# Decay exponents of a gated delta network: from gate sums made once instead of a matmul per chunk, and one gate tile of the next pass made inside the last chunk

### Which function is being tuned?

```python
qkv = silu(causal_conv4(x @ W_qkv.T));  z = x @ W_z.T      # q, k l2-normalised, each used by 2 value heads
beta = sigmoid(x @ W_b.T)
g = -exp(A_log) * softplus(x @ W_a.T + dt_bias);  decay = exp(g)     # one number per token and head
def step(state, (q, k, v, b, d)):
    state = state * d
    delta = (v - k @ state) * b
    state = state + outer(k, delta)
    return state, q @ state
y = rmsnorm(o * silu(z)) * norm_w
x = x + y @ W_out.T
# then x += cross attention(ln(x), ctx), x += quantised ffn(ln(x))
```

### What was edited?

The sums of g that the exponents need no longer come from `exponents` in every pass. `prepare` makes two kinds of them once: `GBLK`, for each token the (negated) running sum of g within its block of 32, and `since`, for each block start i and each token t the negated sum from that start to t, which goes to DRAM as rows. In `delta_net` a pass loads its rows by four DMAs, each broadcast to 32 partitions. VectorE writes the larger of row and block sum into `E` (`bounded`), and ScalarE takes exp(-E + bias) one head at a time, 128x128, with the block sum as bias. `exponents` and `masked_gates` are gone, and the four "D" units of the PSUM order with them. The order of work is shifted as well: products "qk" before `merge_32`, the next pass's projections 2 and 3 earlier, and its first gate tile (`zf`, formerly the first item of a pass) between the steps of the last chunk.

```diff
 def prepare(...):
+            sp.dma_start(tables[:, :], consts[:, CONST_COLS:CONST_COLS + GATE_COLS]).then_inc(s_con, 16)
...
-            sp.wait_ge(s_store, 16 * B + 1)
+            for b in range(B):
+                sp.wait_ge(s_ec, b + 1)
+                sp.dma_start(rows_dram[:, b * G:(b + 1) * G, :].rearrange("i n (m t) -> (n m) i t", t=P),
+                             since[:, b, :].rearrange("p (i t) -> p i t", t=P)).then_inc(s_store, 16)
+            sp.wait_ge(s_store, 2 * 16 * B + 1)
...
-            for i, m in enumerate((C_LE, C_ONE, C_GT)):
-                pe.matmul(ps_g[i][:, :], con[:, m * P:(m + 1) * P],
-                          gates(GLOG), start=True, stop=True).then_inc(s_cum, 1)
+            for b in range(B):
+                if b >= 2:
+                    pe.wait_ge(s_ec, b - 1)
+                pe.matmul(ps_t[b % 2][:, :], flat_glog[:, b * P:(b + 1) * P], tables[:, G_ROWS * P:],
+                          start=True, stop=True).then_inc(s_cum, 1)
+            for i, table in enumerate((blocks, upto, every, after)):
+                pe.matmul(ps_g[i][:, :], table, flat_glog, start=True, stop=True).then_inc(s_cum, 1)
...
+            for b in range(B):
+                act.wait_ge(s_cum, b + 1)
+                act.activation(since[:, b, :], ps_t[b % 2][:, :], ACT.Copy, scale=-1.0).then_inc(s_ec, 1)
+            act.wait_ge(s_cum, B + 1)
+            act.activation(gates(GBLK), ps_g[0][:, :], ACT.Copy, scale=-1.0).then_inc(s_ec, 1)
...
 def delta_net(...):
         @block.sync
+            def rows_of_gates(i):
+                for k in range(P // BLK):
+                    sp.dma_start(since[k * BLK:(k + 1) * BLK, :, :, :].rearrange("p c h t -> p (c h t)"),
+                                 rows_dram[k, i].partition_broadcast(BLK)).then_inc(sem("since_in"), 16)
...
                 if i > 0:
+                    at(sp, "bounded", i - 1, 2, 2)
+                    rows_of_gates(i)
                     passed(i - 1, "pk", 3)
...
                 sp.dma_start(cw[:, i % 2, :, :].rearrange("p a n -> p (a n)"), convw[g]).then_inc(sem("cw_in"), 16)
+                if i == 0:
+                    rows_of_gates(0)
         @block.tensor
-            def exponents(it, c, first=False):
-                fill(pe, it, "D", c, first)
-                at(pe, "gle", it, NC, c + 1)
-                pe.matmul(slot("D", c)[:, :], cst(C_GT), gle[:, c % 2, :, :].rearrange("p h n -> p (h n)"),
-                          start=True, stop=True).then_inc(full("D"), 1)
...
             def body(it, par, last):
-                gate_z(it, 0)
                 gate_z(it, 1)
...
                 lower_32(it)
                 sums(it)
+                products(it, par, "qk", 0)
+                products(it, par, "qk", 1)
                 merge_32(it)
                 if not last:
                     projection(nxt, 0, every)
                 level_64(it, 0)
-                to_tokens(it, par, "tv", 3)
                 if not last:
                     projection(nxt, 1, every)
                 level_64(it, 1)
-                products(it, par, "qk", 0)
+                to_tokens(it, par, "tv", 3)
                 if not last:
                     to_tokens(nxt, par2, "tk", 0)
                 level_64(it, 2)
-                products(it, par, "qk", 1)
-                if not last:
-                    to_tokens(nxt, par2, "tk", 1)
                 solve(it, 0)
                 if not last:
-                    exponents(nxt, 0)
-                    exponents(nxt, 1)
+                    to_tokens(nxt, par2, "tk", 1)
+                if not last:
+                    projection(nxt, 2, front)
                 state_update(it, par, 0)
                 if not last:
-                    exponents(nxt, 2)
-                    exponents(nxt, 3)
+                    projection(nxt, 2, back)
                 within(it, 0)
...
-                    projection(nxt, 2, front)
+                    projection(nxt, 3, front)
...
-                    projection(nxt, 3, front)
+                    gate_z(nxt, 0, front)
                 from_state(it, par, 3, 1)
                 solve(it, 3)
                 if not last:
-                    projection(nxt, 3, back)
+                    gate_z(nxt, 0, back)
         @block.scalar
-            def exponential(it, c, first=False):
-                filled(act, it, "D", c)
-                act.activation(E[:, c, :, :].rearrange("p h n -> p (h n)"), slot("D", c)[:, :],
-                               ACT.Exp).then_inc(free("a", "D"), 1)
+            def exponential(it, par, c):
+                at(act, "cur", it, 1, 1)
+                at(act, "bounded", it, 2, c // 2 + 1)
+                for h in range(HG):
+                    last = act.activation(E[:, c, h, :], E[:, c, h, :], ACT.Exp, scale=-1.0,
+                                          bias=cur[:, par, GBLK, c, h:h + 1])
+                last.then_inc(sem("decays"), 1)
...
                 ins.then_inc(sem("Xm"), 1)
                 if not last:
+                    for c in range(2):
+                        exponential(nxt, par2, c)
                     last_tap(nxt, par2, 0)
                 at(act, "Xm", it, 1, 1)
                 at(act, "Y64_full", it, 2, 1)
                 act.activation(Yc[64:128, pair(0), :, :], ...)
                 if not last:
+                    exponential(nxt, par2, 2)
                     tanh_of_sum(nxt, 0)
+                    exponential(nxt, par2, 3)
                     last_tap(nxt, par2, 1)
                 at(act, "Y64_full", it, 2, 2)
         @block.vector
+            def bounded(it, par, c2, first=False):
+                if not first:
+                    was_read(dve, "v", it - 1, "qk", c2)
+                at(dve, "cur", it, 1, 1)
+                at(dve, "since_in", it, 16 * (P // BLK), 16 * (P // BLK))
+                dve.tensor_tensor(E[:, pair(c2), :, :], since[:, pair(c2), :, :],
+                                  cur[:, par, GBLK, pair(c2), :].unsqueeze(3).to_broadcast([P, 2, HG, P]), ALU.max)\
+                   .then_inc(sem("bounded"), 1)
...
                 rounded_weights(it)
+                attention(it, "qk", 0)
+                attention(it, "qk", 1)
                 if not last:
+                    for c2 in range(2):
+                        bounded(nxt, par2, c2)
                     conv(nxt, par2, 0)
-                values(it, par, 3)
-                if not last:
                     silu(nxt, par2, 0)
                     conv(nxt, par2, 1)
-                attention(it, "qk", 0)
+                values(it, par, 3)
                 if not last:
+                    key_rows(nxt, par2, 0)
                     silu(nxt, par2, 1)
-                    key_rows(nxt, par2, 0)
-                attention(it, "qk", 1)
-                if not last:
                     key_rows(nxt, par2, 1)
         @block.gpsimd
-            def masked_gates(it, par, c):
-                if c >= 2:
-                    filled(pool, it, "D", c - 2)
-                pool.tensor_tensor(gle[:, c % 2, :, :], le, per_head(cur[:, par, GLOG, c, :]), ALU.mult)\
-                    .then_inc(sem("gle"), 1)
```

More of the change, by code:

```diff
@@ L18 @@
 KINDS = 5
-BETA, GLOG, EG, EGC, EGCG = range(KINDS)
+BETA, GBLK, EG, EGC, EGCG = range(KINDS)
 BLK = 32
@@ L28 @@
 GELU_C = float(np.sqrt(2.0 / np.pi))
-C_ID, C_LE, C_GT, C_ONE, C_START = range(5)
-CONST_COLS = 4 * P + BLK * HALF
+C_ID, C_LE, C_ONE, C_START = range(4)
+CONST_COLS = 3 * P + BLK * HALF
+G_GT, G_BLK, G_ROWS = range(3)
+GATE_COLS = (2 + P // BLK) * P
 W1_UNITS = HIDDEN // P
 W2_ROWS = P * HID // HIDDEN
+PASSES = B * G
 UNIT_COLS = HID + P
@@ L50, in constants @@
     row, col = np.divmod(np.arange(BLK * HALF)[None, :], HALF)
-    tables = [p == t, p <= t, p > t, p >= 0 * t, row == 2 * col + p % 2]
+    tables = [p == t, p <= t, p >= 0 * t, row == 2 * col + p % 2, p > t, (p <= t) & (p // BLK == t // BLK)]
+    tables += [(p >= i * BLK) & (p <= t) for i in range(P // BLK)]
     return np.concatenate([np.asarray(a, np.float32) for a in tables], axis=1)
@@ L91, in prepare @@
         ps_ab = ctx.enter_context(nc.psum_tensor("ps_ab", [P, 512], F32))
-        ps_g = [ctx.enter_context(nc.psum_tensor(f"ps_g{i}", [P, 512], F32)) for i in range(3)]
+        ps_g = [ctx.enter_context(nc.psum_tensor(f"ps_g{i}", [P, 512], F32)) for i in range(4)]
+        glog = sb("glog", [P, B * G, NC * HG])
+        tables = sb("a_tables", [P, GATE_COLS])
+        since = sb("a_since", [P, B, 512])
         s_con, s_w, s_x = sem("a_con"), sem("a_w"), sem("a_x")
@@ L211, in _ @@
             pe.wait_ge(s_gate, B + 1)
-            for i, m in enumerate((C_LE, C_ONE, C_GT)):
-                pe.matmul(ps_g[i][:, :], con[:, m * P:(m + 1) * P],
-                          gates(GLOG), start=True, stop=True).then_inc(s_cum, 1)
+            pe.wait_ge(s_con, 32)
+            flat_glog = glog[:, :, :].rearrange("p n m -> p (n m)")
+            for b in range(B):
[3 more added lines that the diff above has]
```

(96 more changed lines are left out.)

29 lines of the change are left out of this document (13 added, 16 removed), and 8 rows, old and new, of the table BODY.

### What did one profiled run look like?

How to read it: one execution, slowest core, us unless ns; L and a number is a source line. 1 busy time by engine, 2 the same in 40 slices (tenths; PEclk the granted TensorE clock), 3 DMA queues, 4 the chain that set the end, 5 groups by cost and what they waited for, 6 DMA issues and landing times. The chain is left out here.

```text
span 3632.5 us, 64695 instructions
## 1 busy us (share of the span) xinstructions
PE 3452.5 (95%) x20328; PEld 2091.4 (58%) x20358; DVE 2213.2 (61%) x3984; ACT 1741.1 (48%) x4467; POOL 1674.0 (46%) x3100
## 2 busy tenths in 40 slices
PE   5899999999999999999999999999999999788997
PEld 4455566565666566665555555555666556555554
DVE  3555565555655566655555555555556555389987
ACT  2344444444444444444444444444444444366664
POOL 0455555555545455545455555555555555121221
PEclk9999999999999999999999999999999999899998
DMA  3211111112111111112111111121111111230000
GB/s 122 87 53 53 52 52 44 41 52 76 64 53 47 35 49 51 53 64 76 53 53 52 53 53 53 64 76 52 53 52 50 37 48 41 72 99 9 9 12 15
DMA packets 112329, 193.51 MB, mean 53 GB/s; under 512 B 54384, under 2 KB 54512, under 8 KB 101872
## 3 DMA queue, kind: packets, MB, share of 16 engines
q1 hardware_dynamic: 111984, 189.21, 15.4%
HBM read 172.39 MB, written 16.79 MB: 52 GB/s over the span
## 5 line engine op out<-in xcount | busy, mean ns | idle before, releaser
L502 PE MATMUL A<-xt,wqkv_sb 128*128 128x512 f32 x2048 | 995.8, 630 | 10.7 <-DMA cw<-in_convw 9.0
L1014 DVE SCALAR_TENSOR_TENSOR cv<-A,cw,cv 128x511 f32<-128x511 f32 (+2 forms) x768 | 573.8, 747 | 445.7 <-ACT cv L790 427.5
L502 PEld LDWEIGHTS A<-xt,wqkv_sb 128*128 128x128 f32 x2048 | 405.3, 203 | 444.7 <-issue 435.8
L1252 POOL TENSOR_TENSOR gle<-con,cur 128x512 f32<-128x512 f32 x128 | 135.1, 1077 | 1027.5 <-PE A L513 1027.5
L577 PE MATMUL A<-wout_sb,yT 128*128 128x512 f32 x1024 | 465.2, 597 | 11.1 <-ACT yT L858 11.1
L553 PE MATMUL A<-wz_sb,xt 128*128 128x512 f32 x1024 | 458.7, 596 | 13.4 <-DVE cv L1014 7.8
L1279 POOL TENSOR_TENSOR Xs<-Xs,Xd 128x126 f32<-128x126 f32 (+22 forms) x992 | 391.9, 395 | 77.8
L1276 POOL TENSOR_TENSOR Xd<-As,Xs 128x126 f32<-128x126 f32 (+22 forms) x992 | 383.7, 387 | 78.8 <-DVE As L1070 8.2
L804 ACT ACTIVATE th<-cv 128x512 f32<-128x512 f32 x256 | 161.3, 630 | 431.7 <-DVE cv L1014 431.7
L790 ACT ACTIVATE cv<-A,cw 128x512 f32<-128x512 f32 x256 | 175.4, 685 | 369.7 <-PE A L502 355.4
L553 PEld LDWEIGHTS A<-wz_sb,xt 128*128 128x128 f32 x1024 | 191.6, 191 | 249.4 <-issue 249.4
(11 more groups left out here) (183 smaller groups left out, 6383.3 us busy)
## 6 DMA issues: line engine op xcount, KB each, us to landing
wqkv_sb<-in_wqkv SPq DMA_DIRECT2D x64, 1024.0 KB, 6.5
wz_sb<-in_wz SPq DMA_DIRECT2D x32, 1024.0 KB, 7.1
wout_sb<-in_wout SPq DMA_DIRECT2D x32, 1024.0 KB, 6.1
wn<-in_wffn SPq DMA_DIRECT2D x32, 320.0 KB, 3.2
a_x<-in_x SPq DMA_DIRECT2D x4, 1024.0 KB, 5.2
xT_scratch<-xts SPq DMA_DIRECT2D x4, 1024.0 KB, 3.9
xt<-xT_scratch SPq DMA_DIRECT2D x4, 1024.0 KB, 4.9
b_xacc<-in_x SPq DMA_DIRECT2D x4, 1024.0 KB, 5.3
```

The lines of the kernel that those rows point to most:

```text
L502: last = pe.matmul(slot(kind, m)[:, :], wqkv_sb[:, k, n * P:(n + 1) * P], xt[:, k, :], start=(k == 0), stop=(k == HC - 1))
L1014: ins = dve.scalar_tensor_tensor(o, slot(kind, m)[:, 0:T - j], cw[:, par, n, TAPS - 1 - j:TAPS - j], o, ALU.mult, ALU.add)
L1252: pool.tensor_tensor(gle[:, c % 2, :, :], le, per_head(cur[:, par, GLOG, c, :]), ALU.mult)\
```

### What were the times without the change?

| what | value |
|---|---|
| median of 3 runs | 3630.99 us |
| profiled execution, its own time | 3634.29 us |
| its span in the profile | 3632.5 us |
| TensorE (PE) busy | 3452.5 us, 95% |
| VectorE (DVE) busy | 2213.2 us, 61% |
| ScalarE (ACT) busy | 1741.1 us, 48% |
| GpSimd (POOL) busy | 1674.0 us, 46% |
| mean granted TensorE clock | 0.965 |
| DMA moved | 193.51 MB |

### Did it help?

Run time went up by 0.86%.

The changed kernel takes 3661.77 us (median of 4 runs, 3658.25 to 3665.97) against 3631.68 us before: a ratio of 1.0086, 95% interval 1.0067 to 1.0106. It is slower by about 30 us. The profiled execution took 3658.25 us, its span is 3656.4 us, at a mean granted TensorE clock of 0.949 (0.965 before).

What follows compares the result with a forecast made beforehand. TensorE was taken to bound the passes. 3631 us less 120 for the exponents, plus 32 of new waits and 12 of startup, gave 3555 us, pulled to 3550 by vanishing operand waits, with a range of 3505 to 3605 us.

Steps and rivals of the forecast that it cites:

- What bounds the passes: In the passes, TensorE is the limit, busy 987.79 of 1000 us; only work it drops or newly awaits moves time much.
- What is removed: In each pass, the exponents' two TensorE blocks of 1.88 us go: 3.8 us, or 120 us over 32 passes.
- What is added: In each pass's merge stage, VectorE's two bounded steps take 2.4 us and ScalarE's 16 exponentials about 4.8 us.
- The startup: Once, more preparation products and copies, four row stores and four loads before the first convolution: about 12 us.
- The failing step: Merge stage, second 64-level step and second key tile's transpose: new TensorE waits of 1 us per pass, 32 us back.
- The way to no gain: Merge stage: the VectorE, ScalarE, VectorE, TensorE chain limits, TensorE waits 4 us every pass, 3653 us; slower by over 0.3%: 0.07.

### Why was the prediction wrong?

It said 3550 us, faster, and the kernel took 3662, slower than before.

**What bounds the passes: right, but it doesn't carry the sum.** TensorE was taken to be the limit, and it is idle for at most 3.3 us of a pass of some 94 in any run. Where it hardly waits, its work shows in the time: products of the exponents' length, put into the kernel with ScalarE's exponentials moved later, cost 119 us, 107 by the length of the rows. Elsewhere it doesn't: with the gate sums in the old order of work the same 107 us were gone and the kernel was only 12 us faster than before.

**What is removed: right in kind, a tenth too large.** It took 120 us off for the exponents, from two rows of 1.88 us a pass. Rows of back-to-back matmuls overlap by their ends: the next row starts 1.72 us after such a row's start, so a pass gives 3.44 us and 31 passes 107 us.

**What is added: right in size.** The 16 exponentials take 2.44 + 1.28 + 1.26 us = 5.0 us where 4.8 were said, the two bounded steps 2.35 us where 2.4 were. The notes of the Trainium skill, "ScalarE: Activation LUTs", section "What ACT_TABLE_LOAD costs", give an activation with a pointer bias about 280 ns + 0.833 ns for each element of a partition, overlapping its neighbour by 93 ns, from which an estimate of 294 ns for 128 elements follows; the trace's eight in 2.44 us, 305 ns each, agree within 4%.

**The startup: right in size.** About 12 us were said, for more work in the preparation and four more loads; the first pass reaches its 32-level (its first products of 32x32 blocks) 10.9 us later. Of these, 6.0 us have come by the first projection. The other 4.9 come behind it, where the clock is lower as well: up to that 32-level it stands at 1.2 GHz for 34.1 us against 20.5, which was not in the reasoning.

**The failing step: new waits of 1 us a pass in the merge stage, 32 us given back, and nothing for the clock.** The stage was the right one, and so was the chain through ScalarE's and VectorE's lists. The points were not: the second 64-level step and the transpose of the second key tile were named, and TensorE waited at the third step (34.1 us in all), at the transpose of the first key tile (30.1 us) and at the first solve (20.1 us). The size was half of what it became, and the clock was put at nothing without a reason. TensorE's idle time rose by 2.00 us a pass, 62 us over 31 passes, and behind those waits the granted clock fell to 1.2 GHz in 22 of 31 passes. The kernel before has one low stretch in 30 of 31 passes, in the 32-merge (177 us in all). After, a second stands behind the waits of the 64-levels (140 us in all), while the first takes 133. Low time rose from 5.73 to 8.81 us a pass, which costs up to half its length, another 48 us. Waits and clock together are 110 us, against 107 removed, so the passes gained nothing, and the start (10.9 us) and all behind the last 32-level (9.0 us) were left as a loss.

The way to no gain that the prediction itself called the strongest had VectorE, ScalarE, VectorE and TensorE as one chain that limits the merge stage, at 3653 us; the chance of a slower kernel was put at 7 in 100. That chain is what the runs show, but its number came close to the measured 3662 us partly by luck: it counted 4 us of waiting a pass and no clock, where 2.00 us of waiting and 1.54 us of clock came.

The fault in weighing it: both engines are half idle on average, and the prediction gave the chain little weight, though their lists run in order and ScalarE is busy without a gap for 7.6 us of the merge stage, from 1601.15 us on. "TensorE: Matmul & The Clock Gate" of the Trainium skill, in its section "Architectural detail: the array is 16× 32×32, not 1× 128×128", has it that ScalarE's and VectorE's queues are strictly first in, first out. By that rule an exponential that is read late delays a last tap behind it that is needed at once, and the trace agrees: the exponentials end 11 to 16 us before GpSimd, their first reader, starts at 1622.57 us, and VectorE stood idle for 5.70 us ahead of the first convolution.

**The main cause of the measured outcome is the place of the exponentials in ScalarE's list.** The change put the 16 exponentials of the next pass ahead of ScalarE's last taps (its part of the next pass's convolutions) and of its negated copies between the 64-level steps. With nothing changed but that place, behind the squares of the second key tile, the kernel takes 3479.88 us: 4.1% faster than before and 182 us faster than with the change as it is. VectorE's wait for the last tap falls from 5.70 to 1.77 us, TensorE's idle time from 3.19 to 1.12 us a pass (64 us in all), the low time from 8.81 to 1.10 us a pass (up to 120 us). The two sum to 184 us, where the 31 intervals from the 32-level of one pass to that of the next get 170 us shorter, so the clock's part is somewhat smaller than its bound; another 11.5 us of the gain lie behind the last 32-level. TensorE's wait at the first solve hardly depends on the exponentials: 17.4 of 20.1 us are left. With only the second half of the exponentials moved it takes 3582.45 us, the wait for the negated copy is gone and that for the key tile stays: each half delays its own successors. That the low clock behind the 64-levels depends on TensorE's pauses there is shown by a third run: with 1.7 us of useless products a pass put into those pauses, and all else as in the change, the low stretch there halves (140 to 65 us), and the kernel takes 3641.36 us, 20 us less. About half of that gain lies in the passes (15 of 28 us in the profiled executions), most of the rest behind the last 32-level, where nothing was added.

**The rival explanations.** That TensorE's new order starves the merge stage falls: with the exponentials moved and TensorE's list as in the change, its idle time is 1.12 us a pass, below the 1.19 of before. That the gate sums cost too much wherever they stand falls also: with them, and all other work in the old order, the kernel takes 3618.49 us, 12 us less than before. That run shows why the order had to change, too: without the exponents the first state update waits 42.8 us in all for VectorE over all passes, as they had filled that gap. And the new order is worth something by itself: with products of the exponents' length put back (and the exponentials late) the kernel takes 3598.84 us, 1.1% below before. No run divides this 1.1% among the parts of the new order. One part is the place of the qk products ahead of the 32-merge: in the kernel with the exponentials late, putting them behind it costs 73 us. Low time rises there from 1.10 to 5.73 us a pass, up to 72 us, and idle time from 1.12 to 1.48 us.

**What stays open.** TensorE does the same up to the end of the 32-merge in the change and with the exponentials late, with the qk products ahead in both; yet the clock falls in the merge in 29 of 31 passes of the one (133 us in all) and in 5 of 31 of the other (34 us). So about 50 of the 182 us hang on something other than the pauses just behind it, and no run tells what. The end of the program is open in part, too: behind the last pass's 32-level the changed kernel takes 549.5 us where before took 540.5 and the kernel with the late exponentials 538.0, though that pass makes no exponentials. TensorE's clock stood low there for 68.3, 55.0 and 44.9 us; why it did is not shown.

### What carries over to other kernels?

Work taken off the limiting engine is only gained if, in the lists of the other engines, the work that replaces it stands behind what the limiting engine waits for next: read the timeline of the stage, not the busy shares of the span. Ask of every instruction when its first reader needs it; here the exponentials were ready 11 to 16 us before GpSimd read them, and their place cost 182 us of 3662. And when small products and short pauses of TensorE stand together, count the clock with them: here 2 us of new waits a pass came with another 1.5 us of clock, and moving independent products ahead of the small ones was worth 73 us.

### What did the runs show of the hardware?

- In the changed kernel the granted clock fell to 1.2 GHz behind three short pauses of TensorE, in one pass 1.39, 1.21 and 0.30 us, among 64x64 products and transposes. It did so in 22 of 31 passes, and in 19 of them stayed there for 6.8 us, longer than the pauses together. The Trainium skill's "TensorE: Matmul & The Clock Gate", section "What's actually happening", has the lower clock as the state at rest, which recent activity of the engine lifts; the run with useless products in the pauses agrees, at half the low time there (140 us in all to 65).
- The clock also fell in the 32-merge, 96 rows of 32x32 products: 5.73 us a pass with the qk products behind the merge, in 28 of 31 passes, though TensorE paused there in only 13 passes (12.7 us in all). With the qk products ahead of it and the exponentials late it stayed up in 26 of 31 passes; with them ahead and the exponentials early, in 2.
- At the lower level the 128x512 rows of a projection start 853 ns apart, at the upper level 429 ns.
- The same list of TensorE gave low time of 1.10 or 8.81 us a pass, by the place of 16 instructions on ScalarE: 182 us of span in a kernel whose TensorE work did not change.
